# Order of two VectorE steps in causal attention: the low part of a row tile's transposed probabilities ahead of the tile's coefficients

### What does this kernel compute?

```python
B, S, D = (8, 1024, 512)
def _forward(x, W_qkv, b_qkv, W_vconv):
    q, k, v = jnp.split(x @ W_qkv + b_qkv, 3, axis=-1)
    scores = jnp.einsum('bid,bjd->bij', q, k) * (1.0 / np.sqrt(d))
    scores = jnp.where(mask, scores, -jnp.inf)          # lower triangle
    A = jax.nn.softmax(scores, axis=-1)
    ...
    C = w0 * v_prev + w1 * v + w2 * v_next
    out = jnp.einsum('bij,bjc->bic', A, C)
    diagA = jnp.diagonal(A, axis1=1, axis2=2)
    out = out - diagA[:, :, None] * (w2 * v_next)
    return out

def _L0_ffn_ref(x, W1, b1, W2, b2):
    h = jnp.einsum('bsd,fd->bsf', x, _ternary(W1)) + b1
    h = jax.nn.gelu(h, approximate=False)
    return jnp.einsum('bsf,df->bsd', h, _ternary(W2)) + b2

x = _layernorm(x + _L0_attn_ref(x, ...), axis=-1)
x = _layernorm(x + _L0_ffn_ref(x, ...), axis=-1)
```

### What was edited?

In each step of the attention loop, and once behind it, `probs_low` of the row tile just transposed is issued ahead of `row_scales` of the same tile. Both write what they wrote, no instruction is added or taken away, and no semaphore changes.

```diff
@@ -914,8 +914,8 @@
                     if it + LEAD < NT and it != V_EARLY:
                         v_out(b, it + LEAD)
                     if it >= 1:
+                        probs_low(b, it - 1)
                         row_scales(b, it - 1)
-                        probs_low(b, it - 1)
                     if it in C_Y:
                         c_low(b, C_Y[it] + 1)
                     row_max(b, it)
@@ -932,8 +932,8 @@
                         v_out(b, V_EARLY + LEAD)
                     if it in C_AT:
                         c_low(b, it)
+                probs_low(b, NT - 1)
                 row_scales(b, NT - 1)
-                probs_low(b, NT - 1)
                 normalize(b, NT - 3)
                 if not last:
                     for c in range(2):
```

### Where does the old version spend its time?

One profiled execution on the slowest core, in us unless ns is written; L12 is line 12 of the kernel. 1 busy time (PEld: TensorE's weight loads), 2 busy tenths in 40 slices (PEclk: granted clock), 3 DMA queues, 4 the chain that ended last, 5 costly groups with the idle time before them and its releaser, 6 DMA issues.

```text
span 1743.4 us, 23522 instructions
## 1 busy us (share of the span) xinstructions
PE 1730.0 (99%) x8008; PEld 1445.5 (83%) x8008; DVE 1256.4 (72%) x2413; ACT 509.8 (29%) x867; POOL 583.6 (33%) x596
## 2 busy tenths in 40 slices
PE   9999999999999999999999999999999999999998
PEld 8888888888888888778888888888888888888887
DVE  7777868676777868578876777667766776677673
ACT  4333334233333334254312221222122212221221
POOL 3645565563645465461221112111211121112110
PEclk9999999999999999999999999999999999999999
DMA  7524252433434252676012021201120212021201
GB/s 264 164 96 156 82 182 90 160 117 120 156 106 159 77 170 90 211 258 226 25 49 73 24 72 48 72 24 72 48 72 24 72 48 72 24 72 48 72 0 49
DMA packets 97362, 172.00 MB, mean 99 GB/s; under 512 B 7218, under 2 KB 22834, under 8 KB 97332
## 3 DMA queue, kind: packets, MB, share of 16 engines
q1 hardware_dynamic: 92468, 159.29, 27.2%
q10 hardware_dynamic: 4432, 10.49, 1.8%
q0 software_dynamic: 432, 1.84, 0.3%
HBM read 121.25 MB, written 50.34 MB: 98 GB/s over the span
## 4 chain that ended last, share of the span: by engine, by line
PE 95%; DVE 2%; DMA 1%; ACT 1%; issue 0%; POOL 0%; ACTq 0%; SPq 0%; POOLq 0%; DVEq 0%
PE psum L482 40%; PE psum L1110 26%; PE psum L1124 26%; PE psum L517 2%; DMA v_rows<-v 1%; DMA v_next<-v_rows 0%; PE psum L524 0%; DVE hid_lo L1255 0%; DVE c_sum L871 0%; PE psum L608 0%; DVE w_below L261 0%; PE psum L610 0%; DMA wqT_raw<-wqT_in 0%; ACT stage L723 0%; DVE w2t L263 0%
## 5 line engine op out<-in xcount | busy, mean ns | idle before, releaser
L1124 PE MATMUL psum<-w2t,hid_hi 128*128 128x512 f32 x1024 | 398.6, 389 | 0.9 <-DVE hid_lo L1255 0.9
L1110 PE MATMUL psum<-x1T_hi,weights 128*128 128x512 f32 x1024 | 399.1, 390 | 0.0
L1110 PE MATMUL psum<-x1T_lo,weights 128*128 128x512 f32 x1024 | 398.5, 389 | 0.0
L1124 PE MATMUL psum<-w2t,hid_lo 128*128 128x512 f32 x1024 | 398.4, 389 | 0.0
L1162 ACT ACTIVATE hid<-psum,b_col 128x512 f32<-128x512 f32 x256 | 176.6, 690 | 707.0 <-PE psum L1110 707.0
L1253 DVE CAST hid_hi<-hid 128x512 fp32r<-128x512 f32 x240 | 115.7, 482 | 238.4 <-ACT hid L1162 237.5
L1124 PEld LDWEIGHTS psum<-w2t,hid_hi 128*128 128x128 f32 x1024 | 192.0, 188 | 41.5 <-issue 1.3
L1110 PEld LDWEIGHTS psum<-x1T_hi,weights 128*128 128x128 f32 x1024 | 192.2, 188 | 40.2 <-DVE weights L263 0.4
L1124 PEld LDWEIGHTS psum<-w2t,hid_lo 128*128 128x128 f32 x1024 | 192.3, 188 | 39.9
L1110 PEld LDWEIGHTS psum<-x1T_lo,weights 128*128 128x128 f32 x1024 | 192.3, 188 | 39.7
L1197 POOL TENSOR_TENSOR var_eps<-mean_var,pool_const 128x1 f32<-128x1 f32 x64 | 21.7, 339 | 562.9 <-DVE mean_var L1269 562.9
(11 more groups left out here) (113 smaller groups left out, 2733.3 us busy)
## 6 DMA issues: line engine op xcount, KB each, us to landing
v_rows<-v SPq DMA_DIRECT2D x64, 256.0 KB, 2.6
v_prev<-v_rows SPq DMA_DIRECT2D x64, 256.0 KB, 2.6
v_next<-v_rows SPq DMA_DIRECT2D x64, 256.0 KB, 3.0
rows<-x_in SPq DMA_DIRECT2D x64, 256.0 KB, 3.8
x_scratch<-rows SPq DMA_DIRECT2D x64, 256.0 KB, 2.0
stage<-xT_in SPq DMA_DIRECT2D x30, 512.0 KB, 5.1
stage<-x_scratch SPq DMA_DIRECT2D x15, 1024.0 KB, 5.4
out<-stage SPq DMA_DIRECT2D x15, 1024.0 KB, 4.2
```

The source lines that it names most:

```text
L1110: mm = pe.matmul(main_ps[f % 2], w1t[:, d, f * P:(f + 1) * P], part[:, u, d, :], start=(d == 0 and part is x1T_hi), stop=(d == KD - 1 and ...
L1124: mm = pe.matmul(out_ps[t], part[:, f % 4, t * P:(t + 1) * P], w2t[:, f, :], start=(f == 0 and part is hid_hi), stop=(f == KF - 1 and part ...
```

### How fast was the old version?

| what | value |
|---|---|
| time, median of 3 runs | 1747.67 us (1747.3 to 1749.65) |
| the profiled execution's own time | 1745.26 us |
| its span in the profile | 1743.4 us |
| PE busy | 1730.0 us (99%) |
| DVE busy | 1256.4 us (72%) |
| POOL busy | 583.6 us (33%) |
| ACT busy | 509.8 us (29%) |
| granted TensorE clock | full in every slice |
| chain that ended last, share of PE | 95% |
| stretch 687 to 808 us (eighth sequence, start of the MLP) | PE busy 115.74 of 121 us |

### What was predicted before the run?

TensorE was taken to bound the kernel. Two longer TensorE waits in the eighth sequence, 0.6 + 1.2 = 1.8 us, on 1747.7 us gave 1749.5 us, range 1747.0 to 1751.6 us.

### Did it help?

Change in run time: +0.28%.

| | before | after |
|---|---|---|
| median of 12 runs | 1747.46 us (1744.72 to 1750.06) | 1751.47 us (1750.11 to 1754.81) |
| profiled execution, time and span | 1745.26, 1743.4 us | 1753.94, 1752.1 us |
| DVE busy | 1256.4 us | 1281.7 us |
| PE busy, stretch 102 to 690 us | 588.00 us | 586.37 us |
| period of a looped sequence | 97.47 us | 98.2 us (98.93 the first time, once 98.84) |

The changed kernel is slower: ratio 1.0028, 95% interval 1.0019 to 1.0036, which is 3.3 to 6.3 us. VectorE runs the same instructions and is busy 25.3 us longer with them.

What follows compares the result with a forecast made beforehand.

Steps and rivals of the forecast that it cites:

- TensorE bounds the kernel.: Looped sequences: TensorE is busy 97.00 of 97 us, so neither order of the two VectorE steps is felt there.
- The low part earlier is worth nothing.: On VectorE: the low part is ready about 0.65 us sooner, worth nothing because TensorE waits for no low part.
- In the looped sequences I expect the slack to take it.: Looped sequences: coefficients 0.29 or 0.69 us later reach ScalarE's diagonal scaling and exponential; slack absorbs this, no time added.
- TensorE's 2.57 us wait in the eighth sequence grows by 0.6 us.: Eighth sequence, TensorE at 750.09: coefficients made behind VectorE's 3.15 us wait delay a load and store chain, adding 0.6 us.
- TensorE's wait of 0.70 us at tile 4 grows by 1.2 us.: Eighth sequence, TensorE at 765.28: tile 3's late coefficients delay scaling, weight sums and exponential without slack, adding 1.2 us.
- The strongest way to the other side: Tile 3's 1.2 us delay reaches TensorE in all eight sequences, about 1757.3 us; a slower result was given chance 0.12.

### Why was the prediction wrong?

The cause of the slowdown: the low part ahead of the coefficients hands the coefficients over later (those of row tile 3 by 1.27 us in a looped sequence). ScalarE's scaling and GpSimd's add of the diagonal term then start later, and so does what stands behind that add on GpSimd's list. GpSimd's work now falls on more of VectorE's instructions that work in SBUF alone, and the layer norm's normalization and the additions among them take over twice as long beside it. The normalization went from 828 to 1112 ns a piece on average, the second addition for the value operand from 1015 to 1140 ns, and VectorE was busy 25.3 us longer with the same instructions. It comes to tile 6's row maximum 0.6 to 0.9 us late, because the addition just ahead takes 1.57 us in place of 0.69 while the normalization there stays slow. TensorE waits for that maximum by way of ScalarE's exponential, 0.25 us, and 0.45 us more at the turn to the next sequence: 98.2 us for a sequence in place of 97.47. Seven times 0.74 us are 5.2 us, within the 3.3 to 6.3 us measured.

Five runs bear this out. With the old order on VectorE and only ScalarE's scaling held until the low part was done, the kernel lost as much (ratio 1.0041, 98.2 to 98.4 us a sequence). With the new order and GpSimd's wide work cut to 8 columns, a sequence took 97.47 us and the normalization 540 ns. With nothing but GpSimd's add held back, a sequence took 97.8 us: the part at tile 6 without the part at the turn. The two other runs, on the turn, are told below. That VectorE simply waited longer for GpSimd's results is excluded: it waited 2.7 us for them over six sequences before and after.

- **"TensorE bounds the kernel."** Right: it is 99% busy before and after, and the time moved by what TensorE waited.
- **"The low part earlier is worth nothing."** Right. The old order with late coefficients, where the low part is not earlier, is no faster than the changed kernel (ratios to the kernel before 1.0041 and 1.0028, with intervals that overlap).
- **"In the looped sequences I expect the slack to take it."** This step failed, and it decided the outcome. The forecast put this term at nothing: it named ScalarE's scaling and exponential as what the late coefficients reach, and expected slack there. It left out GpSimd, whose add is released by that same scaling, and that VectorE's durations depend on what GpSimd does beside them. The trace of the kernel before held it: the same normalization of 128x512 took 0.54 us in some places and up to 1.66 us in others, and each slow one had a wide GpSimd instruction beside it. TensorE's busy 97.00 of 97 us said that nothing was lost there, not how much room was left. At tile 6 a row maximum up to 0.2 us late cost nothing (seen with the new order on the last row tile only), and one 0.6 to 0.9 us late cost 0.25 us. What the runs showed in place of nothing is 0.74 us in each of seven sequences.
- **The turn.** The forecast had no term of its own for it. There the late coefficients of tile 7 make ScalarE's conversion of the next input start late. By itself the slack covers that: with the swap on the last row tile alone, the kernel ran at ratio 1.0002 and 97.5 us a sequence. Together with a VectorE that tiles 0 to 6 have made late it costs TensorE 0.45 us, in all seven turns; with the conversion of half of that input put ahead of the scaling the wait was gone and a sequence took 97.7 us. The slack was there once, and two delays drew on it.
- **"TensorE's 2.57 us wait in the eighth sequence grows by 0.6 us."** Failed. It was 1.20 us. The delay came out earlier, at the second tile's transposes (0.67 to 1.43 us), and this wait behind them shrank. It is also no fixed quantity: it was 2.09 us in the run with the old order in that sequence and 1.05 us in the run with the new order on the last tile only. It follows GpSimd's wait for a load ahead of it, which was 2.85 us before, 1.48 us after, and 2.39 and 1.33 us in those two runs.
- **"TensorE's wait of 0.70 us at tile 4 grows by 1.2 us."** Right in mechanism and size: 1.95 us, so 1.25 more, and 0.71 us where the eighth sequence kept the old order. It is of one sequence, though, and the 5.2 us of the other seven were not in the sum. In the times, the eighth sequence's share is lost in the spread (1.0032 without its swap, 1.0028 with it).
- **The strongest way to the other side** was put as the 1.2 us of tile 3 in all eight sequences, 1757.3 us. That the loss repeats in every sequence was the right thing to fear; the mechanism was another and its price 0.74 us. The coefficients of row tile 3 did come 1.27 us later in every sequence; by themselves they did not reach TensorE there.

The measured 1751.47 us lies just inside the range that ended at 1751.6 us, and that is luck: the forecast 1.8 us were put wholly into the eighth sequence, and the loss came from the seven for which it had nothing. A change of under 0.2% was held likeliest and 0.28% came.

### What carries over to other kernels?

Before moving a small step behind a long one, list everything that the small step releases, on every engine, and ask beside which instructions that work will now run, not only whether somebody waits for it. Where one form of instruction shows two durations in the profile, its neighbours in time are a term of the sum, and a shift of about one microsecond can move many of them from the fast to the slow duration. Slack found at a wait can be spent once: two delays that each fit into it may not fit together.

### What did the runs show of the hardware?

Several of VectorE's SBUF-only instructions took more than twice as long beside GpSimd's elementwise work: the 128x512 normalization took 0.54 us alone and up to 1.66 us beside it, the addition of two SBUF tiles 0.69 and 1.57 us. Not all did: the layer norm's statistics over 128x512 (line 892), also from SBUF to SBUF, took 0.69 to 0.70 us in either case. Instructions that read PSUM kept their times: the low part at 548 and 549 ns a piece, the row maximum of 128x896 at 1.09 and 1.10 us. The Trainium skill, page "GPSIMD Engine Reference", section "Specifications", says that GpSimd's SBUF interfaces are shared with VectorE and contend with those of its instructions that run in a two-port mode or have two inputs in SBUF; the trace agrees for the addition, which has two inputs in SBUF (0.69 to 1.57 us). The normalization has one (0.54 to 1.49 us); whether it runs in a two-port mode no run here shows. GpSimd's 128x512 operations were slower too where they ran beside such work: 1.30 us in some places and 1.75 in others.

In the changed kernel's profiled execution the granted clock went to its lower level (1.2 in place of 2.4 GHz) about 1 us behind the end of TensorE's wait of 1.95 us in the eighth sequence: the four windows of 1 us from 773 us on have it at 0.64, 0.50, 0.50 and 0.66. That cost 1.5 us. The mean granted clock of single runs lies between 0.997 and 1.0 for the kernel before as well, so nothing of the difference is put down to it; whether the longer waits of the eighth sequence make such a drop likelier was not tested.
